# Edge projection of a graph layer: gathers five tiles ahead, reordered parts, and thirteen list sends moved to the softmax

## The chip, the cores and the metric

One Trainium2 chip, one core of it. The metric is the device time of one execution in microseconds (us); the smaller, the better. The engines are TensorE (PE; PEld is its weight load), VectorE (DVE), ScalarE (ACT), GpSimd (POOL) and SyncE (SP, which here only issues DMAs).

## The reference, cut to what matters

```python
# N = 10000 nodes, E = 2500 edges, D = 512, H = 8 heads of 64
x_norm = layernorm(x) * g + b
q, k, v = x_norm @ Wq + bq, x_norm @ Wk + bk, x_norm @ Wv + bv
scores = einsum('ehd,ehd->eh', q[src], k[dst]) * 64 ** -0.5 * edge_attr_8
e = exp(scores - segment_max(scores, src)[src])
att = e / (segment_sum(e, src)[src] + 1e-16)
values = segment_sum(att[:, :, None] * v[dst], src)
x1 = layernorm(x + x + (values @ W1 + b1) @ W2 + b2)
# twice, with node_vec as diagonal and edge_weight on the edges:
h = relu(diag * (x1 @ W0) + segment_sum(ew * (x1 @ W1c)[src], dst) + b)
out = layernorm(x1 + (h + x1) * 0.5)
```

## The kernel before

The kernel runs in parts, one after the other, with a barrier between the first ones (`end_part`): a start (weights split into a high and a low half, counts over all nodes, sort keys), the **projection**, the **softmax** over the edges of a source, the **attention** tiles, and then the two graph convolutions with the dense work of all nodes between them. The change lies in the projection and the softmax.

**Projection.** The 2500 edges are 20 tiles (`ET`) of 125 (`T`). For each tile the rows of x at the edge's source and at its destination are gathered from memory (`xg`, L266, two gathers), normalised (`stats` L362, `moments` L369, `deviation` L324 on ScalarE, `reciprocal` L375, `norm` L383, which writes `xh`), transposed on TensorE into `p_tp` (`turn`, L181), split into a high half on ScalarE (`high`, L316 and L317) and a low half on VectorE (`low`, L391), and multiplied with three weights, three matmuls of 512 columns for each of four blocks (L190, 36 in a tile: `p_q`, `p_k`, `p_v`). VectorE adds the biases (`q_rows` L405, `k_rows` L410, `v_rows` L418), GpSimd multiplies q and k (`multiply`, L275), VectorE sums that into scores (`scores` L426) and weighs them (`weigh` L432), and GpSimd sends the finished row to the place `rank_i` in the sorted table `by_src` (`send_row`, L281). ScalarE finds an edge's place among the 2500 with two passes over all keys (`rank_src` and `rank_dst`, L330), and `place` (L397) makes `rank_i` of it.

Beside that GpSimd writes a list of all nodes, `order`, by 79 (`NC`) indirect sends of 128 numbers each (`send_places`, L297). The attention and the dense work read it; nothing in the projection or the softmax does.

Each engine has its own program, in which step t holds parts for different tiles. GpSimd's step is `multiply(t-1)`, `fetch(t+4)`, `send_row(t-1)`, and then 4 or 5 list sends in steps 0 to 17. `xg` has four buffers. VectorE's step is `v_rows(t-1)`, `stats(t+3)`, `moments(t+3)`, `norm(t+2)`, `q_rows(t)`, `reciprocal(t+3)`, `place(t+1)`, `low(t+1)`, `scores(t-1)`, `weigh(t-1)`, `k_rows(t)`. ScalarE's is `deviation(t+3)`, `rank_src(t+1)`, `high(t+1)`, `rank_dst(t+1)`. TensorE's is q of tile t, `turn(t+1)`, k and v of tile t. q and k have two banks, v has one. The engines go at their own pace and meet only in semaphores: `send_row(t-1)` waits for `weigh(t-1)`, that for `multiply(t-1)`, that for `k_rows(t-1)`.

**Softmax.** GpSimd makes the low halves of three weights (`low`, L855) as ScalarE finishes their high halves (L868); VectorE runs two scans over all edges in between.

Of the kernel before, what the change touches and what calls it, by code (L numbers as in the profile page):

```python
# [35 lines left out]
P = 128  # L36
# [61 lines left out]
def at(part, a):  # L98

    if a.exists():  # L100
        part(a)
# [7 lines left out]
def build(nc, x, src, dst, attr, ew, node_vec, ln_g, ln_b, wq, bq, wk, bk, wv, bv, w1, b1, w2, b2,  # L109
# [86 lines left out]
    with whole:  # L196
# [19 lines left out]
        ones, before = sb("ones", [P, P]), sb("before", [P, P])  # L216


        with ExitStack() as ph:
# [29 lines left out]
            node_i, place_i = sb("node_i", [P, NC], I32), sb("place_i", [P, NC], I32)  # L249
            c_made, c_pos, c_list = sem("c_made"), sem("c_pos"), sem("c_list")  # L250
# [4 lines left out]
            def project_gpsimd(pool, ahead):  # L255
# [28 lines left out]
                def step(a):  # L284
                    at(multiply, a.later(-1))
                    at(fetch, a.later(4))
                    at(send_row, a.later(-1))
# [6 lines left out]
                def send_places(first, end):  # L294
                    for t in range(first, end):
                        alone(pool)
                        pool.indirect_dma_start(order, bass.IndirectOffsetOnAxis(ap=place_i[:, t:t + 1], axis=0), node_i[:, t:t + 1], None,  # L297
                                                bounds_check=bound["N"], oob_is_err=False).then_inc(c_list, 16)

                def step_all(a):  # L300
                    step(a)
                    if 0 <= a.c < ET - 2:
                        send_places(NC * a.c // (ET - 2), NC * (a.c + 1) // (ET - 2))
# [4 lines left out]
                pool.wait_ge(c_list, 16 * NC)  # L308

            def project_scalar(act, ahead):  # L310
# [33 lines left out]
                def step(a):  # L344
                    at(deviation, a.later(3))
                    at(rank_src, a.later(1))
                    at(high, a.later(1))
                    at(rank_dst, a.later(1))
# [8 lines left out]
            def project_vector(dve, ahead):  # L357
# [78 lines left out]
                def step(a):  # L436
                    at(v_rows, a.later(-1))
                    at(stats, a.later(3))
                    at(moments, a.later(3))
                    at(norm, a.later(2))  # L440
                    at(q_rows, a)
                    at(reciprocal, a.later(3))
                    at(place, a.later(1))
                    at(low, a.later(1))
                    at(scores, a.later(-1))
                    at(weigh, a.later(-1))
                    at(k_rows, a)

# [341 lines left out]
        with ExitStack() as ph:  # L790
# [8 lines left out]
            place_i = sb("fill_place_i", [T, ET], I32)  # L799
# [40 lines left out]
            def _(pool):  # L840
                nc.gpsimd.iota(place_i[:, :], [[P, ET]], base=0, channel_multiplier=1).then_inc(s_pos, 1)
# [15 lines left out]

                low(0)
                low(1)
                low(2)  # L860
# [34 lines left out]
            def _(dve):  # L895
# [33 lines left out]
                nc.vector.tensor_copy(place_f[:, :], place_i[:, :]).then_inc(s_f9, 1)  # L929
# [1474 lines left out]
```

## Time and profile before

| | us |
|---|---|
| median of 3 runs | 1208.08 |
| lowest and highest | 1204.1, 1211.77 |
| the profiled execution | 1205.97 |
| its span, first to last instruction | 1204.2 |

| engine | busy us | share of the span |
|---|---|---|
| PE | 1044.3 | 87% |
| PEld | 799.2 | 66% |
| DVE | 780.5 | 65% |
| POOL | 774.1 | 64% |
| ACT | 547.1 | 45% |

The profile is of one execution. Times in its rows count from the first instruction. Busy shares are means over parts with different limits: the projection runs from 46.8 to 265.1 us, the softmax from there to 308.0 us. Issuing an ordinary DMA isn't busy time, but GpSimd's indirect DMAs stand in its rows with the time it spends on them.

### The profile page before, as it was taken

What the parts mean: (1) busy time and instruction counts of PE and PEld (TensorE: products, weight loads), DVE (VectorE), ACT (ScalarE), POOL (GpSimd) and SP (SyncE); (2) the same over time, 40 slices, a digit from 0 to 9 for tenths busy, and PEclk for the clock granted to TensorE, in tenths of its full rate; (3) what the DMA queues carried; (4) which work ended last, traced back from release to release, by engine and by line L of the source; (5) the groups of instructions that cost most, each with busy time, mean ns of one, the idle gap of its engine ahead of it and who ended that gap; (6) DMA issues with size and microseconds to landing.
All of it is one profiled execution on the core that took longest, in us unless ns stands there. A gap on an engine that the chain in (4) does not pass through costs nothing. (4 is left out here: it accounts for less than half of the span.)

```text
span 1204.2 us, 15603 instructions
## 1 busy us (share of the span) xinstructions
PE 1044.3 (87%) x4756; PEld 799.2 (66%) x4756; DVE 780.5 (65%) x1811; ACT 547.1 (45%) x914; POOL 774.1 (64%) x757
## 2 busy tenths in 40 slices
PE   4698988966599999995799979999799899999983
PEld 2486776745478878871577757777577667776762
DVE  7766666647766676632677845555477766688874
ACT  3455555623244444431444533443344445577652
POOL 6268888733777856746866656655665575488872
PEclk9799999978699999995899989999899999999997
DMA  8522222110343345316654322222343476666781
GB/s 257 180 68 66 78 78 77 45 34 33 77 65 104 81 132 158 94 53 201 189 166 150 114 74 91 82 86 83 113 131 127 161 243 232 219 179 221 242 271 68
DMA packets 91702, 154.28 MB, mean 128 GB/s; under 512 B 36562, under 2 KB 36812, under 8 KB 91370
## 3 DMA queue, kind: packets, MB, share of 16 engines
q0 software_dynamic: 37200, 79.00, 22.4%
q1 hardware_dynamic: 53056, 71.79, 18.0%
q10 hardware_dynamic: 1364, 2.50, 0.8%
q8 instruction: 39, 0.64, 0.2%
q14 instruction: 43, 0.35, 0.1%
HBM read 102.07 MB, written 67.95 MB: 141 GB/s over the span
## 5 line engine op out<-in xcount | busy, mean ns | idle before, releaser
L190 PE MATMUL n_mm<-w_slot_hi,n_hi 128*128 128x512 f32 (+2 forms) x276 | 115.0, 417 | 1.2 <-DVE n_lo L2202 1.1
L1592 POOL DMA_INDIRECT out<-n_s,node_of x39 | 39.9, 1024 | 108.3 <-ACT n_s L1661 65.6
L190 PE MATMUL n_mm<-w_slot_lo,n_hi 128*128 128x512 f32 (+2 forms) x276 | 109.2, 396 | 0.0
L190 PE MATMUL n_mm<-w_slot_hi,n_lo 128*128 128x512 f32 (+2 forms) x276 | 109.0, 395 | 0.0
L330 ACT ACTIVATE waste<-key_row,key_col 125x2500 bf16<-125x2500 f32 x40 | 94.7, 2367 | 5.7 <-PEq L160 5.7
L297 POOL DMA_INDIRECT order<-node_i,place_i x79 | 78.0, 988 | 24.1 <-issue 24.1
L190 PE MATMUL n_mm<-w_dense_hi,n_hi 128*128 128x512 f32 x196 | 90.1, 460 | 2.6 <-DVE n_h L1715 2.6
L190 PE MATMUL n_mm<-w_dense_lo,n_hi 128*128 128x512 f32 x196 | 78.4, 400 | 0.0
L190 PE MATMUL n_mm<-w_dense_hi,n_lo 128*128 128x512 f32 x196 | 78.1, 398 | 0.0
L1586 POOL TENSOR_TENSOR n_xs<-n_xs,half_c 128x512 f32<-128x512 f32 (+1 forms) x59 | 76.3, 1294 | 2.3 <-DMA n_xs<-in_x,node_of 1.0
L1580 POOL DMA_INDIRECT n_xs<-in_x,node_of x59 | 59.5, 1009 | 17.1 <-issue 16.8
L2164 DVE SCALAR_TENSOR_TENSOR res<-dst_sum,neigh_b 126x512 f32<-126x512 f32 x40 | 27.6, 691 | 63.1 <-issue 32.8
L266 POOL DMA_INDIRECT xg<-in_x,edge_i x40 | 44.9, 1121 | 35.9 <-issue 34.0
L1633 ACT ACTIVATE n_x<-n_xs,n_rs 128x512 f32<-128x512 f32 (+1 forms) x59 | 48.1, 816 | 32.5 <-DVE n_rs L1692 32.5
L1959 POOL DMA_INDIRECT g_pair<-z_rows,dplace x40 | 43.3, 1083 | 28.0 <-issue 27.7
L1623 ACT ACTIVATE n_rs<-n_mv,eps 128x1 f32<-128x1 f32 (+1 forms) x59 | 17.3, 293 | 96.4 <-DVE n_mv L1680 96.1
L1698 DVE TENSOR_TENSOR n_lo<-n_tp,n_hi 128x512 fp32r<-128x512 f32 (+1 forms) x59 | 40.6, 688 | 31.2 <-ACT n_hi L1641 30.2
L2300 PE MATMUL dst_sum<-g_pair,dst_match 126*126 126x512 f32 x80 | 50.2, 713 | 11.5 <-ACT g_pair L2049 7.1
L190 PEld LDWEIGHTS n_mm<-w_slot_hi,n_lo 128*128 128x128 f32 (+2 forms) x276 | 51.5, 186 | 13.0
L190 PEld LDWEIGHTS n_mm<-w_slot_hi,n_hi 128*128 128x128 f32 (+2 forms) x276 | 51.6, 187 | 11.6 <-DVE n_lo L2202 1.9
L190 PEld LDWEIGHTS n_mm<-w_slot_lo,n_hi 128*128 128x128 f32 (+2 forms) x276 | 51.8, 188 | 9.6
L190 PE MATMUL p_q<-w_query_hi,p_hi 128*125 128x512 f32 x80 | 34.6, 432 | 23.5 <-DVE p_lo L391 16.7
(399 smaller groups left out, 3346.1 us busy)
## 6 DMA issues: line engine op xcount, KB each, us to landing
neigh<-res SPq DMA_DIRECT2D x60, 256.0 KB, 2.9
x_src<-x SPq DMA_DIRECT2D x20, 256.0 KB, 2.2
z_rows<-z SPq DMA_DIRECT2D x20, 256.0 KB, 2.9
z_rows<-res SPq DMA_DIRECT2D x20, 256.0 KB, 2.4
n_xs<-x_src SPq DMA_DIRECT2D x20, 256.0 KB, 3.9
x_mid<-n_x SPq DMA_DIRECT2D x19, 256.0 KB, 2.4
m_mid<-n_h SPq DMA_DIRECT2D x19, 256.0 KB, 2.7
n_xs<-x_mid SPq DMA_DIRECT2D x19, 256.0 KB, 3.1
```

Source lines behind the costliest of these rows:

```text
L190: last = nc.tensor.matmul(bank[0:m, :], a[:, k, 0:m], b[:, k, :], start=(n == 0), stop=(n == 3 * KC - 1))
L266: pool.indirect_dma_start(xg[j][b4][:, :], None, x, bass.IndirectOffsetOnAxis(ap=edge_i[:, j, a.t:a.t + 1], axis=0), bounds_check=bound["N ...
L297: pool.indirect_dma_start(order, bass.IndirectOffsetOnAxis(ap=place_i[:, t:t + 1], axis=0), node_i[:, t:t + 1], None, bounds_check=bound[" ...
L330: nc.scalar.activation(waste[:, j, :], key_row[:, j, :], ACT.Sign, scale=-1.0, bias=key_col[:, j, bass.ds(a.t, 1)], accum_out=sums[:, j, b ...
L1580: self.pool.indirect_dma_start(xs[b][0:m, :], None, x, bass.IndirectOffsetOnAxis(ap=node_of[0:m, c:c + 1], axis=0), bounds_check=self.node ...
L1586: nc.gpsimd.tensor_tensor(xs[b][0:m, :], xs[b][0:m, :], half_c[0:m, :], ALU.add).then_inc(n_y, 1)
L1592: self.pool.indirect_dma_start(out, bass.IndirectOffsetOnAxis(ap=node_of[0:m, c:c + 1], axis=0), s2[c % NS][0:m, :], None, bounds_check=se ...
L1633: nc.scalar.activation(x1s[c % 8][0:m, :], xs[c % NX][0:m, :], ACT.Identity, scale=rs[0][b][0:m, 1:2], bias=rs[0][b][0:m, 2:3])\
L1698: nc.vector.tensor_tensor(lo1[b][:, :, 0:m], chunks(tp1[:, :], m), hi1[b][:, :, 0:m].bitcast(F32), ALU.subtract)\
L1959: pool.indirect_dma_start(g[b][0:TC, :], None, z_rows if s.first else z2_rows, bass.IndirectOffsetOnAxis(ap=dplace[:, 2, t:t + 1], axis=0) ...
L2164: nc.vector.scalar_tensor_tensor(res[b][0:TC, :], sum_ps[t % NSUM][0:TC, :], 1.0 if s.first else 1.0 / 3.0, neigh_b[0:TC, s.c0:s.c0 + D], ...
L2300: nc.tensor.matmul(sum_ps[b][0:TC, :], match[t], g[bg][0:TC, :], start=True, stop=True).then_inc(s.sum, 1)
```

## The change

Four edits. GpSimd gathers rows of x one step earlier (`fetch(a.later(5))`), with tile 4 gathered ahead of the loop. ScalarE does `high` first in its step. VectorE does `low` right after `moments`, and `place` last. Of the 79 list sends 66 (`EARLY`) stay in the projection, now spread over all 20 steps (3 or 4 in each), and 13 go to the softmax: 4 ahead of its first `low`, 9 between its second and third, where the wait for all 79 now stands too. The two index tiles live longer for that, and one tile of the softmax gets another name.

```diff
@@ -214,6 +214,15 @@
         neigh_b = sb("neigh_b", [P, 2 * D])
         node_of = sb("node_of", [P, MID], I32)
         ones, before = sb("ones", [P, P]), sb("before", [P, P])
+        node_i, place_i = sb("node_i", [P, NC], I32), sb("place_i", [P, NC], I32)
+        c_list = nc.alloc_semaphore("c_list")
+        EARLY = 66
+
+        def send_places(pool, first, end, bound):
+            for t in range(first, end):
+                alone(pool)
+                pool.indirect_dma_start(order, bass.IndirectOffsetOnAxis(ap=place_i[:, t:t + 1], axis=0), node_i[:, t:t + 1], None,
+                                        bounds_check=bound, oob_is_err=False).then_inc(c_list, 16)
 
 
         with ExitStack() as ph:
@@ -246,8 +255,7 @@
             p_q, p_k, p_v, p_qk, p_sc, p_row = sem("p_q"), sem("p_k"), sem("p_v"), sem("p_qk"), sem("p_sc"), sem("p_row")
             p_rank = [sem("p_rank_src"), sem("p_rank_dst")]
             CE = 5
-            node_i, place_i = sb("node_i", [P, NC], I32), sb("place_i", [P, NC], I32)
-            c_made, c_pos, c_list = sem("c_made"), sem("c_pos"), sem("c_list")
+            c_made, c_pos = sem("c_made"), sem("c_pos")
             project_sems = list(part_sems)
             part_sems.clear()
             UN = 4
@@ -283,7 +291,7 @@
 
                 def step(a):
                     at(multiply, a.later(-1))
-                    at(fetch, a.later(4))
+                    at(fetch, a.later(5))
                     at(send_row, a.later(-1))
 
                 if ahead:
@@ -291,21 +299,15 @@
                         fetch(Tile(None, c, UN, ET))
                     return
 
-                def send_places(first, end):
-                    for t in range(first, end):
-                        alone(pool)
-                        pool.indirect_dma_start(order, bass.IndirectOffsetOnAxis(ap=place_i[:, t:t + 1], axis=0), node_i[:, t:t + 1], None,
-                                                bounds_check=bound["N"], oob_is_err=False).then_inc(c_list, 16)
-
                 def step_all(a):
                     step(a)
-                    if 0 <= a.c < ET - 2:
-                        send_places(NC * a.c // (ET - 2), NC * (a.c + 1) // (ET - 2))
+                    if 0 <= a.c < ET:
+                        send_places(pool, EARLY * a.c // ET, EARLY * (a.c + 1) // ET, bound["N"])
+                fetch(Tile(None, 4, UN, ET))
                 pool.wait_ge(c_pos, 1)
                 tiles(pool, step_all, ET, UN, after=1)
                 for b4 in range(4):
                     pool.wait_ge(sent_row[b4], 16 * (ET // 4))
-                pool.wait_ge(c_list, 16 * NC)
 
             def project_scalar(act, ahead):
                 def high(a):
@@ -342,9 +344,9 @@
                     at(high, a.later(1))
 
                 def step(a):
+                    at(high, a.later(1))
                     at(deviation, a.later(3))
                     at(rank_src, a.later(1))
-                    at(high, a.later(1))
                     at(rank_dst, a.later(1))
 
                 if ahead:
@@ -437,14 +439,14 @@
                     at(v_rows, a.later(-1))
                     at(stats, a.later(3))
                     at(moments, a.later(3))
+                    at(low, a.later(1))
                     at(norm, a.later(2))
                     at(q_rows, a)
                     at(reciprocal, a.later(3))
-                    at(place, a.later(1))
-                    at(low, a.later(1))
                     at(scores, a.later(-1))
                     at(weigh, a.later(-1))
                     at(k_rows, a)
+                    at(place, a.later(1))
 
                 def norms(a):
                     at(stats, a.later(3))
@@ -796,7 +798,7 @@
             key9 = m_all[0:T, KEYS:ET, :].rearrange("p t d -> p (t d)")[:, 0:E]
             val9 = sb("val9", [R, E])
             act_table = sb("exp_table", [1, 1])
-            place_i = sb("fill_place_i", [T, ET], I32)
+            fill_place_i = sb("fill_place_i", [T, ET], I32)
             run_ends = sb("run_ends", [T, ET])
             own, turn0 = sb("own", [T, ET + 1]), sb("turn0", [T, T])
             again = sb("again", [T, ET])
@@ -838,7 +840,7 @@
 
             @block.gpsimd
             def _(pool):
-                nc.gpsimd.iota(place_i[:, :], [[P, ET]], base=0, channel_multiplier=1).then_inc(s_pos, 1)
+                nc.gpsimd.iota(fill_place_i[:, :], [[P, ET]], base=0, channel_multiplier=1).then_inc(s_pos, 1)
                 nc.gpsimd.memset(last_row[:, :], 0.0).then_inc(s_pos, 1)
                 nc.gpsimd.memset(turn0[:, :], 0.0).then_inc(s_turn, 1)
                 pool.wait_ge(s_turn, 1)
@@ -855,8 +857,12 @@
                         last = nc.gpsimd.tensor_tensor(w[1][:, k, :], stage[i][:, k, :], w[0][:, k, :].bitcast(F32), ALU.subtract)
                     last.then_inc(s_lo, 1)
 
+                bound = pool.to_reg(N - 1)
+                send_places(pool, EARLY, EARLY + 4, bound)
                 low(0)
                 low(1)
+                send_places(pool, EARLY + 4, NC, bound)
+                pool.wait_ge(c_list, 16 * NC)
                 low(2)
 
             @block.scalar
@@ -926,7 +932,7 @@
 
                 dve.wait_ge(s_pos, 3)
                 dve.wait_ge(s_in, MOVED)
-                nc.vector.tensor_copy(place_f[:, :], place_i[:, :]).then_inc(s_f9, 1)
+                nc.vector.tensor_copy(place_f[:, :], fill_place_i[:, :]).then_inc(s_f9, 1)
                 nc.vector.tensor_copy(field9[:, :, 0:H], near[:, :, 0:H]).then_inc(s_f9, 1)
                 nc.vector.memset(own[:, ET:ET + 1], -1.0).then_inc(s_own, 1)
                 nc.vector.tensor_copy(own[:, 0:ET], near[:, :, SRC - WS]).then_inc(s_own, 1)
```

GpSimd in the projection, before, from `fetch(4)` of step 0 to the sends of step 3 (`qk` is the product of `qs` and `ks`, `xg` the gathered rows, `order` the node list; x4 counts equal instructions in a row):

```order
L266 DMA xg_0<-in_x,edge_i 128x512 x2
L297 DMA order<-node_i,place_i 10000x1 x4
L275 TENSOR_TENSOR qk<-qs,ks 125x512
L266 DMA xg_1<-in_x,edge_i 128x512 x2
L281 DMA by_src<-row,rank_i 2500x524
L297 DMA order<-node_i,place_i 10000x1 x4
L275 TENSOR_TENSOR qk<-qs,ks 125x512
L266 DMA xg_2<-in_x,edge_i 128x512 x2
L281 DMA by_src<-row,rank_i 2500x524
L297 DMA order<-node_i,place_i 10000x1 x5
```

The same place now:

```order
L274 DMA xg_0<-in_x,edge_i 128x512 x2
L274 DMA xg_1<-in_x,edge_i 128x512 x2
L224 DMA order<-node_i,place_i 10000x1 x3
L283 TENSOR_TENSOR qk<-qs,ks 125x512
L274 DMA xg_2<-in_x,edge_i 128x512 x2
L289 DMA by_src<-row,rank_i 2500x524
L224 DMA order<-node_i,place_i 10000x1 x3
L283 TENSOR_TENSOR qk<-qs,ks 125x512
L274 DMA xg_3<-in_x,edge_i 128x512 x2
L289 DMA by_src<-row,rank_i 2500x524
L224 DMA order<-node_i,place_i 10000x1 x3
```

Two pairs of gathers stand ahead of the first product, each later pair is one tile further on, and 3 sends stand where 4 or 5 stood.

GpSimd at the end of the projection and the start of the softmax, before:

```order
L297 DMA order<-node_i,place_i 10000x1 x5
L275 TENSOR_TENSOR qk<-qs,ks 125x512
L281 DMA by_src<-row,rank_i 2500x524
L275 TENSOR_TENSOR qk<-qs,ks 125x512
L281 DMA by_src<-row,rank_i 2500x524
L275 TENSOR_TENSOR qk<-qs,ks 125x512
L281 DMA by_src<-row,rank_i 2500x524
```

and now, from `multiply(17)` on; the last rows are the softmax, after the barrier:

```order
L283 TENSOR_TENSOR qk<-qs,ks 125x512
L289 DMA by_src<-row,rank_i 2500x524
L224 DMA order<-node_i,place_i 10000x1 x3
L283 TENSOR_TENSOR qk<-qs,ks 125x512
L289 DMA by_src<-row,rank_i 2500x524
L224 DMA order<-node_i,place_i 10000x1 x4
L283 TENSOR_TENSOR qk<-qs,ks 125x512
L289 DMA by_src<-row,rank_i 2500x524
```

```order
L850 AFFINE_SELECT last_row<-last_row 125x1
L224 DMA order<-node_i,place_i 10000x1 x4
L857 TENSOR_TENSOR w_lo<-w_raw,w_hi 128x512 x4
L857 TENSOR_TENSOR w_dense_lo<-w_raw,w_dense_hi 128x512 x4
L224 DMA order<-node_i,place_i 10000x1 x9
L857 TENSOR_TENSOR w_conv_lo<-w_raw,w_conv_hi 128x512 x4
```

The last two steps had no list sends and have 3 and 4 now; the softmax has 4 and 9.

VectorE in one step of the projection, before, from `moments` to `k_rows`:

```order
L369 BN_AGGR mv<-st 125x2 x2
L383 TENSOR_SCALAR xh_0<-xg_2,mv,rs 125x512 x2
L405 TENSOR_TENSOR qs<-p_q,q_bias 125x512
L375 RECIPROCAL rs<-rs 125x2
L397 TENSOR_SCALAR rank_i<-sums 125x1
L391 TENSOR_TENSOR p_lo_1<-p_tp,p_hi_1 128x4x125 x2
L426 TENSOR_REDUCE score<-qk 125x8
L432 SCALAR_TENSOR_TENSOR row<-score,attr_s 125x8
L410 TENSOR_TENSOR ks<-p_k,k_bias 125x512
```

and now:

```order
L371 BN_AGGR mv<-st 125x2 x2
L393 TENSOR_TENSOR p_lo_1<-p_tp,p_hi_1 128x4x125 x2
L385 TENSOR_SCALAR xh_0<-xg_2,mv,rs 125x512 x2
L407 TENSOR_TENSOR qs<-p_q,q_bias 125x512
L377 RECIPROCAL rs<-rs 125x2
L428 TENSOR_REDUCE score<-qk 125x8
L434 SCALAR_TENSOR_TENSOR row<-score,attr_s 125x8
L412 TENSOR_TENSOR ks<-p_k,k_bias 125x512
L399 TENSOR_SCALAR rank_i<-sums 125x1
```

`low` (`p_lo`) stands ahead of `norm` (`xh`), and `place` (`rank_i`) behind `k_rows`.

## Rows read from the trace of the kernel before

**Rows 1.** Projection: window; us, busy us of PE, PEld, DVE, ACT, POOL, PEclk, DMA, GB/s

```profile
46.80:265.10 218.30, 190.49 (x872) 150.36 (x872) 134.24 (x321) 117.69 (x135) 157.75 (x151) 0.96 0.25 81
```

**Rows 2.** Waits in the projection: us in total, times, longest us

```profile
DVE st L362 <- DMA xg<-in_x,edge_i: 26.1, 27, 2.0
...
PE p_q L190 <- DVE p_lo L391: 16.7, 12, 2.2
...
DVE rank_i L397 <- ACT waste L330: 18.2, 18, 1.4
...
DVE score L426 <- POOL qk L275: 11.4, 8, 4.9
```

**Rows 3.** GpSimd, timeline, two tiles: start us, us, instruction, [idle before <-releaser]

```profile
117.34 1.29 POOL L275 TENSOR_TENSOR qk<-qs,ks 125x512 f32<-125x512 f32 x1
...
118.80 1.09 POOL L266 DMA_INDIRECT xg<-in_x,edge_i  x1 [0.16 <-issue]
...
121.51 1.01 POOL L281 DMA_INDIRECT by_src<-row,rank_i  x1 [0.30 <-issue]
...
122.82 0.99 POOL L297 DMA_INDIRECT order<-node_i,place_i  x1 [0.31 <-issue]
...
127.65 1.31 POOL L275 TENSOR_TENSOR qk<-qs,ks 125x512 f32<-125x512 f32 x1
...
139.25 1.33 POOL L275 TENSOR_TENSOR qk<-qs,ks 125x512 f32<-125x512 f32 x1
```

**Rows 4.** TensorE, timeline: q of tiles 1 and 2, of tile 8, last matmul of v

```profile
58.23 0.40 PE L190 MATMUL p_q<-w_query_hi,p_hi 128*125 128x512 f32 x1
...
67.43 0.40 PE L190 MATMUL p_q<-w_query_hi,p_hi 128*125 128x512 f32 x1
...
129.73 0.63 PE L190 MATMUL p_q<-w_query_hi,p_hi 128*125 128x512 f32 x1 [2.18 <-DVE p_lo L391]
...
253.60 0.40 PE L190 MATMUL p_v<-w_attn_hi,p_lo 128*125 128x512 f32 x1
```

**Rows 5.** GpSimd, timeline: first row send, products of tiles 1, 15, 16, 17, 19, last send

```profile
67.26 1.01 POOL L281 DMA_INDIRECT by_src<-row,rank_i  x1 [6.29 <-DVE row L432]
...
73.42 1.32 POOL L275 TENSOR_TENSOR qk<-qs,ks 125x512 f32<-125x512 f32 x1
...
226.17 1.31 POOL L275 TENSOR_TENSOR qk<-qs,ks 125x512 f32<-125x512 f32 x1
...
235.56 1.31 POOL L275 TENSOR_TENSOR qk<-qs,ks 125x512 f32<-125x512 f32 x1
...
246.00 1.31 POOL L275 TENSOR_TENSOR qk<-qs,ks 125x512 f32<-125x512 f32 x1
...
254.55 1.27 POOL L275 TENSOR_TENSOR qk<-qs,ks 125x512 f32<-125x512 f32 x1
...
257.51 1.00 POOL L281 DMA_INDIRECT by_src<-row,rank_i  x1 [1.69 <-DVE row L432]
```

**Rows 6.** GpSimd, timeline: the low halves in the softmax

```profile
271.61 5.31 POOL L855 TENSOR_TENSOR w_lo<-w_raw,w_hi 128x512 fp32r<-128x512 f32 x4 [5.54 <-ACT w_hi L868]
...
276.88 5.03 POOL L855 TENSOR_TENSOR w_dense_lo<-w_raw,w_dense_hi 128x512 fp32r<-128x512 f32 x4
...
301.57 1.26 POOL L855 TENSOR_TENSOR w_conv_lo<-w_raw,w_conv_hi 128x512 fp32r<-128x512 f32 x1 [19.66 <-ACT w_conv_hi L868]
```

**Rows 7.** Tile order: ns min/median/max of a list send, and us to its landing

```profile
L297 POOL DMA_INDIRECT order<-node_i,place_i x79: 969/975/1237, 50.4 to 245.0; - x79
DMA to landing us min/median/max: 3.3/3.7/5.3
```

**Rows 8.** Groups of instructions: count, busy us, mean ns, idle before

```profile
L383 DVE TENSOR_SCALAR xh<-xg,mv,rs 125x512 f32<-125x512 f32 x34 | 19.8, 622 | 0.0
...
L405 DVE TENSOR_TENSOR qs<-p_q,q_bias 125x512 f32<-125x512 f32 x19 | 12.9, 678 | 0.1
...
L330 ACT ACTIVATE waste<-key_row,key_col 125x2500 bf16<-125x2500 f32 x40 | 94.7, 2367 | 5.7 <-PEq L160 5.7
```

## The prediction

> **What bounds the kernel now.** I read the busy times by window first. In the projection TensorE is busy for 190.49 of 218.30 us, and GpSimd for 157.75 with the short gaps around its DMAs left out [rows 1]. That names two candidates and decides nothing, so I went to the waits. VectorE waits 26.1 us for gathered rows, 18.2 us for ScalarE's rank passes and 11.4 us for GpSimd's products; TensorE waits 16.7 us for `low` [rows 2]. A reader might stop there and call it a pipeline that gathers too late. The timeline of GpSimd says why the rows are late: it has no idle time. From product to product it needs 10.31 us with 4 list sends and 11.60 with 5, and what stands as idle between its rows are the 0.16 and 0.30 us that belong to issuing a DMA [rows 3]. One list send is thus worth 1.29 us of GpSimd's queue, and a step without any is 5.15 us. TensorE, while nothing holds it up, goes from q of tile 1 to q of tile 2 in 9.20 us [rows 4]. GpSimd sets the pace of the projection, at 10.9 us a tile, and the waits of the others are how they see it.
>
> I check that claim by adding up GpSimd's queue. From product 1 (73.42) to product 15 (226.17) it has 14 steps and 62 sends: 14 x 5.15 + 62 x 1.29 = 152.1 us, measured 152.75 [rows 5]. Behind that there are no gathers left, and a step is 9.39 us with 4 sends and 10.44 with 5: 4.1 us and the sends [rows 5]. Its last row send starts at 257.51, 3.5 us after TensorE's last matmul (254.0) [rows 4, 5], and the softmax starts 7.6 us later.
>
> **The list sends, 13 fewer in the projection.** This is the term that moves the end. The first row send starts at 67.26, after GpSimd has waited 6.29 us for VectorE's row [rows 5]. With 3 sends instead of 4 behind it, 6.16 us to product 1 become 4.87. Taking 0.5 us for the later start (below), product 1 starts at 72.6. From there 13 steps with gathers and 43 sends: 13 x 5.15 + 43 x 1.29 = 122.4, with the 0.6 us by which the same sum fell short before 123.0, so product 14 at 195.6. The last five steps have no gathers and 3, 4, 3, 3, 4 sends: 5 x 4.1 + 17 x 1.29 = 42.4, product 19 at 238.0. From the last product to the last row send it is 2.96 us [rows 5]: 241.0 instead of 257.51, a gain of 16.5 us. The last two steps got 7 sends where none stood, which costs about 9 us of what the steps before them gain. That is in the sum.
>
> **The gathers, one step earlier.** Their number stays. Tile 4's pair and tile 5's stand ahead of product 0 now, where GpSimd waited for VectorE anyway. After the first row send 13 pairs are left instead of 14; the sum above has that, and it is worth 5.15 - 4.1 = 1.1 us. The 26.1 us of waits for rows should go altogether: the rows come a whole step sooner. But that time isn't gained, since GpSimd would still be the last to be ready, and VectorE's wait turns into one for `qk`. A gather waits for `norm(t+1)`, which VectorE does ahead of the `k_rows(t-1)` that GpSimd has waited for by then, so the deeper fetch adds no wait.
>
> **The other order on ScalarE and VectorE.** ScalarE's busy time is 117.69 us for 20 tiles and VectorE's 134.24 [rows 1], 5.9 and 6.7 us a tile against 9.4, so neither can set the pace by its work. `high` ahead of a rank pass saves the first row up to 2.37 us; `norm` and `q_rows` ahead of `scores` cost it up to 2 x 0.62 + 0.68 = 1.9 us [rows 8]. The first row send can so shift by -2.4 to +1.9; I take +0.5, because VectorE's wait for the rank pass was about 1 us at a time and not 2.4 [rows 2]. Later steps hide both behind GpSimd.
>
> **Does TensorE take over?** At 9.20 us it would start q of tile 19 at 58.23 + 18 x 9.20 = 223.8 and end by 233.0. GpSimd's products come on average every 9.4 us up to product 14, so it falls 3 us behind TensorE in that time. TensorE doesn't stop for it: product 14 at 195.6 is 9.8 us ahead of q of tile 17 (58.23 + 16 x 9.20 = 205.4), and VectorE needs about 5 us of that for `scores` up to the next `low`. So TensorE runs through, and the end is GpSimd's.
>
> **The 13 sends in the softmax.** GpSimd waits 5.54 us ahead of the first low half and 19.66 ahead of the third [rows 6]. Four sends are 4 x 1.29 = 5.2 us, nine are 11.6. The first four end inside the gap, the nine at 276.88 + 5.03 + 11.6 = 293.5 by the clock of before, their last landing 3.3 to 5.3 us after its issue [rows 7], before 298.8; the third low half begins at 301.57. I cost them at nothing. That cover is 0.3 us thick at the first place and 3 us at the second: each microsecond more at the second goes straight to the end of the softmax, the first has more room, as TensorE wants that half only 16 us later. Nearest rows for a higher price: the longest list send took 1.237 us against 0.975 [rows 7], 0.26 x 13 = 3.4 us in all.
>
> The Trainium skill speaks against this placing (SBUF — State Buffer, section "SBUF: two separate sides"): VectorE and GpSimd share a port pair which one of them holds for a whole instruction, and GpSimd can't write the descriptors of its DMAs while VectorE runs a fast copy or tensor_scalar. By that rule a send beside `norm` would wait for most of it; of 79 sends beside 36 such pairs of passes the median is 0.975 and the longest 1.237 us [rows 7], so the trace shows little of it. The section behind it ("A bandwidth-pool intuition that's wrong") has a DMA of about 620 ns become 3100 beside such a copy; if each of the thirteen met one, an estimate from that is 32 us in all, and the sum by it would be a loss.
>
> **The rivals.** (1) *TensorE sets the end.* If GpSimd's short steps were shorter than I add up, the last row send would follow TensorE's end by 3.5 us as before: 236.5, a gain of 21.0 us, 1187. Against it: the sum fits 14 steps to 0.6 us. (2) *`norm` meets the product.* `norm` now starts when `low` ends, which is about when GpSimd starts its product in the early steps. If each product waited for one of the two passes, 0.62 x 14 = 8.7 us, the gain would be 7.8 us: 1200. For it: both are new neighbours. Against: they drift apart by the step. (3) *The time comes back in the softmax.* The sends take the DMA queues while the source fields are loaded, or end behind the third low half. Fully exposed, 13 x 1.29 = 16.8 us eat the gain: 1208, the change has moved work and saved nothing. Against: the two gaps. (4) *Slower: TensorE's clock.* After a gap of 2.18 us a matmul took 0.63 instead of 0.40 us [rows 4], the level of 1.2 instead of 2.4 GHz. If a projection without gaps were granted the low level, a tile would cost 36 x 0.23 = 8.3 us more. TensorE has 241.0 - 236.5 = 4.5 us of room and the gain is 16.5, so from (4.5 + 16.5) / 8.3 = 2.5 tiles on the kernel is slower; with 5 such tiles it is 1229. Against: 0.96 was granted in this stage [rows 1], and the low level follows a gap.
>
> **How the numbers follow.** The profiled execution took 1205.97 us; less 16.5 is 1189.5. The median of the three runs is 1208.08, so the forecast is 1191.6. About 1% (12 us) is what a measurement of this kernel can tell from no change. Chances: the forecast, a gain of 13 to 19 us, 0.60; rival 1 0.12; rival 2 0.15, a third of it above 12 us; rival 3, a gain between 0 and 12, 0.10; rival 4 0.03. Faster by over 1%: 0.60 + 0.12 + 0.05 = 0.77; within 1%: 0.20; slower: 0.03. The range reaches down to rival 1 with 2 us for the spread of runs, 1185, and up to rival 2, 1201; the most of rival 3 and rival 4 are left out.
>
> **What the changed profile would show.** VectorE's wait for gathered rows near zero, a wait for `qk` in its place. GpSimd solid from the first row send on, 9.0 us with 3 sends and 10.3 with 4. TensorE without gaps between tiles 1 and 19, every 9.2 us. The last row send near 241, 8 us after TensorE's last matmul, not 3.5. In the softmax the four sends end by 5.3 us after the small setup, the third low half waits for ScalarE as before, and the stage keeps its 43 us. I am wrong if product-to-product times exceed that sum (rival 2), if GpSimd waits for rows in the middle of the stage (rival 1), or if the softmax is longer than 44 us (rival 3).

## The result, and the profile after

| | before | after |
|---|---|---|
| median, us | 1207.27 (8 runs) | 1199.74 (8 runs) |
| lowest and highest | 1204.1, 1211.77 | 1197.65, 1201.62 |
| the profiled execution, and its span | 1205.97, 1204.2 | 1200.4, 1198.7 |

The ratio is 0.9937 [0.9917, 0.9956]: 7.5 us faster, inside the range, against a forecast gain of 16.5 us. The projection came within 2.6 us of the sum at its last row send. The softmax got 5.0 us longer.

**The projection.** The waits of the changed kernel between 47 and 250 us; the columns are those of [rows 2].

```profile
DVE score L428 <- POOL qk L283: 36.5, 14, 7.8
...
POOL by_src L289 <- DVE row L434: 16.4, 7, 6.3
```

VectorE's wait for gathered rows and TensorE's wait for `low` [rows 2] are gone, and VectorE's wait for GpSimd's product has grown from 11.4 to 36.5 us. On GpSimd's timeline stand the first row send, the products of tiles 1, 14 and 19, and the last row send, which answer to [rows 5].

```profile
67.85 1.01 POOL L289 DMA_INDIRECT by_src<-row,rank_i  x1 [6.29 <-DVE row L434]
...
72.75 1.33 POOL L283 TENSOR_TENSOR qk<-qs,ks 125x512 f32<-125x512 f32 x1
...
197.41 1.33 POOL L283 TENSOR_TENSOR qk<-qs,ks 125x512 f32<-125x512 f32 x1
...
240.57 1.30 POOL L283 TENSOR_TENSOR qk<-qs,ks 125x512 f32<-125x512 f32 x1
243.56 1.01 POOL L289 DMA_INDIRECT by_src<-row,rank_i  x1 [1.69 <-DVE row L434]
```

Forecast were 72.6, 195.6, 238.0 and 241.0 us for the three products and the last row send; measured are 72.75, 197.41, 240.57 and 243.56. TensorE's last matmul of v starts at 232.46, against 253.60 [rows 4]. Its second row here stands for the 20 small transposes in the softmax, spoken of below.

```profile
232.46 0.39 PE L190 MATMUL p_v<-w_attn_hi,p_lo 128*125 128x512 f32 x1
...
287.79 4.36 PE L1031 MATMUL three_bank<-ident,top 9*125 9x9 f32 x20 [2.63 <-DVE top L957]
```

The same transposes before:

```profile
301.45 2.34 PE L1025 MATMUL three_bank<-ident,top 9*125 9x9 f32 x20 [2.66 <-DVE top L951]
```

**The softmax.** From its first load (`src_fields`) to the attention's first (`vrow`) it took 42.8 us before (265.14 to 307.98) and 47.8 us now (251.42 to 299.25). GpSimd's timeline, against [rows 6]: the first of four list sends, two low halves, six of the nine sends, and the third low half.

```profile
252.77 1.00 POOL L224 DMA_INDIRECT order<-node_i,place_i  x1 [0.41 <-issue]
...
257.90 5.31 POOL L857 TENSOR_TENSOR w_lo<-w_raw,w_hi 128x512 fp32r<-128x512 f32 x4 [0.31 <-ACT w_hi L874]
263.17 5.12 POOL L857 TENSOR_TENSOR w_dense_lo<-w_raw,w_dense_hi 128x512 fp32r<-128x512 f32 x4
268.40 0.98 POOL L224 DMA_INDIRECT order<-node_i,place_i  x1
...
272.25 3.94 POOL L224 DMA_INDIRECT order<-node_i,place_i  x1 [0.30 <-issue]
276.50 0.97 POOL L224 DMA_INDIRECT order<-node_i,place_i  x1 [0.30 <-issue]
277.77 5.36 POOL L224 DMA_INDIRECT order<-node_i,place_i  x1 [0.31 <-issue]
283.43 5.09 POOL L224 DMA_INDIRECT order<-node_i,place_i  x1 [0.30 <-issue]
...
290.09 0.97 POOL L224 DMA_INDIRECT order<-node_i,place_i  x1 [0.30 <-issue]
292.27 4.96 POOL L857 TENSOR_TENSOR w_conv_lo<-w_raw,w_conv_hi 128x512 fp32r<-128x512 f32 x4 [1.21 <-DMA order<-node_i,place_i]
```

The four sends ahead of the first low half cost nothing: it starts 6.5 us into the stage, as before. The third low half no longer waits for ScalarE, as it did in [rows 6], but for its own list sends: the nine take from 268.40 to 291.06, 22.7 us instead of 11.6. Six of the nine last 0.97 or 0.98 us, and three last 3.94, 5.36 and 5.09. VectorE's timeline shows what ran beside them.

```profile
271.82 2.75 DVE L949 TENSOR_TENSOR m_all<-m_all 9x2499 f32<-9x2499 f32 x1
274.61 1.45 DVE L951 TENSOR_SCALAR gap<-m_all 9x2501 f32<-9x2501 f32 x1
...
277.00 5.35 DVE L955 TENSOR_TENSOR_SCAN m_all<-gap,val 9x2500 f32<-9x2500 f32 x1
282.38 5.35 DVE L957 TENSOR_TENSOR_SCAN top<-gap,m_all 9x2500 f32<-9x2500 f32 x1
...
292.19 0.32 DVE L963 TENSOR_TENSOR below<-src_fields,three_bank 125x160 f32<-125x160 f32 x1 [2.68 <-PE three_bank L1031]
```

L949 compares neighbouring keys (`m_all` with itself), L951 makes `gap` of that, and L955 and L957 are the two scans. The send at 277.77 ends at 283.13, 0.78 us after the first scan; the one at 283.43 ends at 288.52, 0.79 us after the second. The send at 272.25 ends 1.62 us after the compare, and 0.13 us after the `gap` instruction behind it. The send at 276.50, begun half a microsecond ahead of a scan, is over in 0.97 us although the scan runs beside its second half. Over all 79 list sends the row that answers to [rows 7] has a longest of 5.359 us, where it was 1.237:

```profile
L224 POOL DMA_INDIRECT order<-node_i,place_i x79: 966/984/5359, 53.2 to 290.1; - x79
```

ScalarE's part of the third high half is this row, and ends at 287.86:

```profile
285.69 2.17 ACT L874 ACTIVATE w_conv_hi<-w_raw 128x512 fp32r<-128x512 f32 x4
```

So the third low half began 292.27 - 287.86 = 4.4 us late. The rest of the 5.0 us lies behind that low half: from its end to the attention it takes 2.02 us instead of 1.48. In all eight kernels with thirteen list sends in the softmax this stretch is 2.01 to 2.03 us, in the five with none, seven or eight of them 1.46 to 1.61 (e1, e3, e4 and e11 below, and before). Why is open. VectorE's small copies beside the low half are not the reason: in e9 below VectorE is done at 290.40, ahead of that low half, and the stretch is 2.03.

### The profile page after: what moved, and what is told of

Read it like the earlier page. It is cut to its first block and busy times, and to the rows that moved or that the text cites. A ratio compares the mean times of both kernels' runs of the same rounds, so it can differ in the third digit from the quotient of the medians.

```text
span 1198.7 us, 15605 instructions
## 1 busy us (share of the span) xinstructions
PE 1044.1 (87%) x4756; PEld 803.9 (67%) x4756; DVE 776.0 (65%) x1811; ACT 547.3 (46%) x914; POOL 787.7 (66%) x757
## 5 line engine op out<-in xcount | busy, mean ns | idle before, releaser
L224 POOL DMA_INDIRECT order<-node_i,place_i x79 | 90.3, 1142 | 24.9 <-issue 24.8
L1586 POOL DMA_INDIRECT n_xs<-in_x,node_of x59 | 59.4, 1007 | 17.2 <-issue 16.8
L2306 PE MATMUL dst_sum<-g_pair,dst_match 126*126 126x512 f32 x80 | 50.3, 715 | 11.6 <-ACT g_pair L2055 7.1
L190 PEld LDWEIGHTS n_mm<-w_slot_hi,n_lo 128*128 128x128 f32 (+2 forms) x276 | 51.7, 187 | 12.9
L190 PEld LDWEIGHTS n_mm<-w_slot_hi,n_hi 128*128 128x128 f32 (+2 forms) x276 | 51.7, 187 | 11.4 <-DVE n_lo L2208 1.8
L1430 DVE TENSOR_TENSOR a_lo_x<-a_tp_x,a_hi_x 128x500 fp32r<-128x500 f32 x20 | 13.6, 680 | 63.5 <-ACT a_hi_x L1315 63.5
```

The lines of the kernel that those rows point to most:

```text
L190: last = nc.tensor.matmul(bank[0:m, :], a[:, k, 0:m], b[:, k, :], start=(n == 0), stop=(n == 3 * KC - 1))
L1586: self.pool.indirect_dma_start(xs[b][0:m, :], None, x, bass.IndirectOffsetOnAxis(ap=node_of[0:m, c:c + 1], axis=0), bounds_check=self.node ...
L2306: nc.tensor.matmul(sum_ps[b][0:TC, :], match[t], g[bg][0:TC, :], start=True, stop=True).then_inc(s.sum, 1)
```

## The experiments

The question was why the nine sends took twice their time. The theory: VectorE's instructions with two operands in SBUF (compare and scans) hold off GpSimd's work on an indirect DMA until they end. Rivals: sends are slow in this stage whatever VectorE does (busy queues, late landings, a third low half that waits for 79 landings); any long VectorE instruction does it, whatever memory it reads; or the loss is TensorE's clock, since the transposes (L1031) took 4.36 us where they took 2.34 before. The second question was what each part of the change is worth. "Softmax" below is counted as above, "attention" is where it ends, and "rows" is the time from the first row send to the last. The last column is the kernel before, measured together with the run.

| run | rows, us | last row send | softmax, us | attention | median, us | before beside it |
|---|---|---|---|---|---|---|
| before | 190.3 | 257.51 | 42.8 | 307.98 | 1207.27 | |
| after | 175.7 | 243.56 | 47.8 | 299.25 | 1199.74 | 1207.27 |
| e1_all_in_projection | 189.4 | 258.24 | 42.7 | 309.32 | 1208.77 | 1206.39 |
| e2_sends_moved_only | 182.9 | 249.92 | 47.8 | 305.26 | 1204.95 | 1206.39 |
| e3_seven_in_softmax | 183.3 | 251.48 | 42.6 | 302.21 | 1202.79 | 1206.39 |
| e4_sends_in_the_waits | 172.6 | 239.81 | 42.7 | 290.73 | 1190.79 | 1206.39 |
| e5_sends_after_scans | 176.3 | 245.50 | 56.3 | 309.63 | 1211.0 (one) | 1207.47 (one) |
| e6_scan_reads_psum | 176.3 | 243.09 | 48.8 | 299.70 | 1198.6 (one) | 1207.47 (one) |
| e7_scan_pieces_sbuf | 175.7 | 243.59 | 49.1 | 300.50 | 1202.1 (one) | 1207.47 (one) |
| e8_scans_one_sbuf_operand | 175.7 | 241.91 | 43.4 | 293.17 | 1190.15 (one) | 1208.44 |
| e9_scans_repeated_sbuf | 175.7 | 242.14 | 47.7 | 297.73 | 1197.46 (one) | 1208.44 |
| e10_gathers_only_order_kept | 175.9 | 243.51 | 47.8 | 299.18 | 1200.27 (one) | 1208.44 |
| e11_eight_in_softmax | 168.5 | 237.67 | 42.9 | 288.69 | 1187.45 | 1208.44 |

After and e5 to e9 have the same projection, word for word, and yet their last row sends lie up to 3.6 us apart (241.91 to 245.50). That spread arises ahead of the first row send, which starts between 66.19 and 69.22 us; from there to the last one it is 175.7 to 176.3 us in all six. So two kernels are compared below by the columns "rows" and "softmax". A difference of up to 3.6 us between two single executions in the columns "last row send", "attention" or "median" can be chance.

**e1_all_in_projection.** All 79 list sends stay in the projection, the rest of the change is kept.

```diff
-        EARLY = 66
+        EARLY = NC
-                send_places(pool, EARLY, EARLY + 4, bound)
-                send_places(pool, EARLY + 4, NC, bound)
```

> The changed kernel with all 79 list sends in the projection (spread over its 20 steps) and none in the softmax; gathers and orders as changed. Theory (GpSimd's queue sets the projection, the sends in the softmax are held off there): 13 x 1.29 = 16.8 us come back in the projection and 5.0 us go from the softmax, which is 43 us again, so about 1211 us, no faster than the kernel before. Rival (the gain comes from gathers and orders): stays near 1200 us. Rival (GpSimd's queue sets it but the softmax loss is something else): 1216 us.

Measured: ratio 1.001 [0.9987, 1.0032]. The softmax is back at 42.7 us, and VectorE's waits for rows are gone here too, yet from the first to the last row send it takes 189.4 us against 190.3. Fetching earlier and the new order give a microsecond at most while GpSimd has the same queue.

**e2_sends_moved_only.** The sends are moved; gathers run four tiles ahead and the parts stand in the old order.

```diff
-                    at(fetch, a.later(5))
+                    at(fetch, a.later(4))
-                fetch(Tile(None, 4, UN, ET))
...
-                    at(low, a.later(1))
+                    at(place, a.later(1))
+                    at(low, a.later(1))
-                    at(place, a.later(1))
```

> The kernel before with the 13 sends moved and nothing else: gathers four ahead, both old orders. Theory: the queue of GpSimd is as short as in the changed kernel but for one pair of gathers, and rows arrive late in some steps; the last row send some 0 to 5 us later than in the changed kernel, 1200 to 1205 us. Rival (the gathers and orders carry the gain): 1208 us or more.

Measured: ratio 0.9986 [0.9969, 1.0004], 1.4 us faster at the median, which can't be told from no change. The softmax is again 47.8 us. In the projection the last row send comes at 249.92, 6.4 us later than in the changed kernel, where 0 to 5 had been expected; from the first row send on it is 7.2 us more. Its waits between 47 and 250 us:

```profile
POOL by_src L289 <- DVE row L433: 21.7, 11, 6.2
...
DVE st L363 <- DMA xg<-in_x,edge_i: 16.0, 20, 1.5
```

GpSimd waits 21.7 us in 11 places for VectorE's row, where the changed kernel has 16.4 in 7, and VectorE waits 16.0 us for gathered rows. Once GpSimd's queue is shorter, the gathers do set the pace.

**e10_gathers_only_order_kept.** The changed kernel with the old orders on ScalarE and VectorE, gathers five tiles ahead: the diff of e2 without its `fetch` lines.

> The changed kernel with both old orders of ScalarE and VectorE, but gathers five ahead and the 13 sends in the softmax. The softmax starts at 257.5 with the sends alone moved and at 251.4 in the changed kernel. Theory (the earlier gather carries the difference, since VectorE waits for rows before the products): 252 to 253 us. Rival (the order carries it): 256 us or later.

Measured: last row send 243.51, against 243.56 in the changed kernel. From the first row send on it is 175.9 us against 175.7, and 182.9 in e2. So the order of parts is worth nothing that shows, and the earlier gather is worth 7.0 us (6.1 at the attention's start).

**e3_seven_in_softmax.** Four sends ahead of the first low half and three behind the second, 72 in the projection.

```diff
-        EARLY = 66
+        EARLY = NC - 7
```

> The changed kernel with 72 sends in the projection and 7 in the softmax: 4 ahead of the first low half and 3 behind the second, where VectorE has no instruction with two operands in SBUF yet. Theory: the 7 take 1.0 us each, the third low half starts when ScalarE is done (no wait for a send), the softmax is 43 to 45 us instead of 47.9; the projection is 6 x 1.29 = 7.7 us longer; 1202 us. Rival (the softmax is longer for TensorE's clock, or for any send in it): softmax stays at 47 to 48 us, 1207 us.

Measured: ratio 0.9963 [0.9946, 0.998]. GpSimd's timeline, the last of the three sends and the third low half:

```profile
279.14 0.97 POOL L224 DMA_INDIRECT order<-node_i,place_i  x1 [0.30 <-issue]
295.75 4.93 POOL L857 TENSOR_TENSOR w_conv_lo<-w_raw,w_conv_hi 128x512 fp32r<-128x512 f32 x4 [15.64 <-ACT w_conv_hi L874]
```

The three sends end at 280.1, where the compare has only begun (279.59), the longest of all 79 lasts 1.107 us, and the third low half waits for ScalarE again. The stage has its 42.6 us. The six sends that went back cost 183.3 - 175.7 = 7.6 us in the projection, 1.3 us each. So it is not the softmax as such that makes a send dear, nor the number of landings it waits for.

**e5_sends_after_scans.** The nine sends wait until both scans are done.

```diff
                 low(1)
+                pool.wait_ge(s_top, 1)
                 send_places(pool, EARLY + 4, NC, bound)
```

> The changed kernel, but GpSimd waits for the end of VectorE's second scan before the nine sends. Theory (a send is held off while VectorE works on two operands in SBUF): all nine take 0.97 to 1.1 us, though they come later; the softmax is about 55 us. Rival (the sends fill up their DMA queue): three or more of the nine still take 4 to 5 us.

Measured: the stage is 56.3 us long. First and last of the nine, and the third low half:

```profile
290.27 0.98 POOL L224 DMA_INDIRECT order<-node_i,place_i  x1 [20.15 <-DVE top L958]
...
300.51 0.97 POOL L224 DMA_INDIRECT order<-node_i,place_i  x1 [0.30 <-issue]
302.69 4.92 POOL L857 TENSOR_TENSOR w_conv_lo<-w_raw,w_conv_hi 128x512 fp32r<-128x512 f32 x4 [1.21 <-DMA order<-node_i,place_i]
```

All nine last 0.97 to 0.99 us, in the same stage and with the same 79 landings awaited, and the last one still costs the low half 1.2 us for its landing. The slowness belongs to what VectorE runs.

**e6_scan_reads_psum** and **e7_scan_pieces_sbuf.** To let the first scan read one operand from PSUM it had to be cut into five pieces of 500. e6 has the pieces with that operand in PSUM, e7 the same pieces with both in SBUF.

```diff
+                for m in range(NB):
+                    dve.wait_ge(s_piece, m)
+                    lo_, hi_ = QT * T * m, QT * T * (m + 1)
+                    nc.vector.tensor_tensor_scan(run[:, lo_:hi_], gap[:, lo_:hi_], wide[:, m, :],
...
-                pe.wait_ge(s_ev2, 1)
+                pe.wait_ge(s_run, NB)
```

(e7 reads `val9[:, lo_:hi_]` in place of `wide[:, m, :]`.)

> The first scan is cut into five pieces of 500 columns, each of which reads one operand from PSUM and one from SBUF; TensorE's third product waits for the last piece, since it writes one of those banks. The second scan is as before. Theory: the send beside the first scan takes 1.0 us, the one beside the second scan still 5. Rival (any long instruction of VectorE or the scan as such holds sends off): the send beside the first scan is still stretched by a piece or more.

> The same five pieces and the same waits, but both operands from SBUF. Theory: sends beside the pieces are stretched, each to the end of a piece (1.1 us) or of several, since the next piece follows at once; 2 us or more each. Rival: same sends as with the operand in PSUM.

Measured: every send beside the pieces took 0.97 us in e6, and nearly so in e7. The send in e6 that begins 0.77 us into the first piece:

```profile
276.99 0.97 POOL L224 DMA_INDIRECT order<-node_i,place_i  x1 [0.30 <-issue]
```

The send at the same place in e7 and the two behind it, and VectorE in e7:

```profile
277.76 1.19 POOL L224 DMA_INDIRECT order<-node_i,place_i  x1 [0.30 <-issue]
279.26 0.98 POOL L224 DMA_INDIRECT order<-node_i,place_i  x1 [0.30 <-issue]
280.55 0.98 POOL L224 DMA_INDIRECT order<-node_i,place_i  x1 [0.30 <-issue]
```

```profile
276.99 1.18 DVE L959 TENSOR_TENSOR_SCAN m_all<-gap,val 9x500 f32<-9x500 f32 x1
278.20 5.09 DVE L959 TENSOR_TENSOR_SCAN m_all<-gap,m_all,val 9x500 f32<-9x500 f32 x4
```

The send at 277.76 takes 1.19 us and ends 0.78 us after the first piece, as a held one does; the one in e6 takes 0.97. The later sends of e7 can't tell the two apart. Behind a held send the next begins 0.78 + 0.30 = 1.1 us after the end of a piece, a piece comes every 1.28 us, so it begins 0.2 us before the end of the next piece. Held until 0.8 us after that end, it lasts its usual 0.98 us all the same: the one at 279.26 ends at 280.24, and its piece by 279.45. The expected 2 us or more each was a miss. Cutting the scan nearly frees the sends by itself, the pair differs by a fifth of a microsecond in one send, and that is too little to settle whether memory or length does it. No send began beside the second scan of e6, so that half of its expectation stayed untested. Both gained nothing in time, as the third low half waited for ScalarE 10.9 and 10.7 us, behind a TensorE product that now had to wait for the scan's pieces.

**e8_scans_one_sbuf_operand** and **e9_scans_repeated_sbuf.** Both scans stay whole. Their first operand becomes one number repeated 2500 times, in e8 from PSUM, in e9 from SBUF. So both leave the borders between the sources out of the segment maximum.

```diff
-                nc.vector.tensor_tensor_scan(run[:, :], gap[:, 0:E], val9[:, :], 0.0, ALU.add, ALU.max)...
+                nc.vector.tensor_tensor_scan(run[:, :], three[0:R, 440:441].to_broadcast([R, E]), val9[:, :], ...   # e8
+                nc.vector.tensor_tensor_scan(run[:, :], gap[:, 0:1].to_broadcast([R, E]), val9[:, :], ...           # e9
```

> The changed kernel, but both scans of the softmax take a repeated single value from PSUM instead of the gap row, so each reads only one operand from SBUF; each stays one instruction over 2500 columns. This leaves the borders between sources out of the segment maximum. Theory (two operands in SBUF hold a send off): the two sends that took 5.36 and 5.09 us beside the scans take 1.0 us now; the one beside the compare of the keys (3.94) stays. Rival (the length of the instruction, or any reading of SBUF, holds it off): both still take about 5 us.

> As the run before, but the repeated value comes from SBUF; it leaves out the same part of the segment maximum. Theory: both long sends are back, 5.1 to 5.4 us. Rival (the repeated value, not its memory, frees the send): 1.0 us.

GpSimd in e8: the send beside the compare, the first and the last of the four beside the scans, the third low half. Then VectorE in e8, `gap` and the two scans.

```profile
270.55 3.85 POOL L224 DMA_INDIRECT order<-node_i,place_i  x1 [0.30 <-issue]
...
275.97 0.97 POOL L224 DMA_INDIRECT order<-node_i,place_i  x1 [0.30 <-issue]
...
279.80 0.97 POOL L224 DMA_INDIRECT order<-node_i,place_i  x1 [0.30 <-issue]
286.23 4.93 POOL L857 TENSOR_TENSOR w_conv_lo<-w_raw,w_conv_hi 128x512 fp32r<-128x512 f32 x4 [5.45 <-ACT w_conv_hi L874]
```

```profile
272.81 1.45 DVE L951 TENSOR_SCALAR gap<-m_all 9x2501 f32<-9x2501 f32 x1
...
275.20 5.34 DVE L955 TENSOR_TENSOR_SCAN m_all<-three_bank,val 9x2500 f32<-9x2500 f32 x1
280.58 5.35 DVE L957 TENSOR_TENSOR_SCAN top<-three_bank,m_all 9x2500 f32<-9x2500 f32 x1
```

The same in e9:

```profile
270.80 3.90 POOL L224 DMA_INDIRECT order<-node_i,place_i  x1 [0.30 <-issue]
...
276.27 5.37 POOL L224 DMA_INDIRECT order<-node_i,place_i  x1 [0.30 <-issue]
281.95 5.08 POOL L224 DMA_INDIRECT order<-node_i,place_i  x1 [0.30 <-issue]
...
290.79 4.91 POOL L857 TENSOR_TENSOR w_conv_lo<-w_raw,w_conv_hi 128x512 fp32r<-128x512 f32 x4 [1.21 <-DMA order<-node_i,place_i]
```

```profile
275.51 5.35 DVE L955 TENSOR_TENSOR_SCAN m_all<-gap,val 9x2500 f32<-9x2500 f32 x1
280.89 5.35 DVE L957 TENSOR_TENSOR_SCAN top<-gap,m_all 9x2500 f32<-9x2500 f32 x1
```

TensorE's transposes in e9:

```profile
286.30 2.34 PE L1031 MATMUL three_bank<-ident,top 9*125 9x9 f32 x20 [2.63 <-DVE top L957]
```

The scans last 5.34 or 5.35 us in both, with the same shape and the same operation, and the send at 275.97 in e8 begins as long after its scan's start as the one at 276.27 in e9 (0.8 us). With the repeated number in PSUM it takes 0.97 us, and so do the three behind it; with it in SBUF 5.37, and the next, beside the second scan, 5.08. (The sends of e8 were through before its second scan, so only the first scan is compared in both.) The softmax is 43.4 us in e8 and 47.7 in e9. The device times, 1190.15 and 1197.46, are of one execution each. The send beside the compare, which was left alone, is long in both (3.85 and 3.90). This settles the cause for the scans: not the length of VectorE's instruction by itself, but where its operands lie. For the compare it is argued from the likeness and was not tried. It also rules the clock out, because e9's transposes ran at 2.34 us and the stage was still 47.7 us long.

**e4_sends_in_the_waits.** Seven sends in the softmax as in e3. The 72 of the projection aren't spread evenly: four stand ahead of the first row send and one ahead of each of the last six, where GpSimd waited 6.29 and 1.69 us for VectorE's row.

```diff
-        EARLY = 66
+        EARLY = NC - 7
+        AHEAD_OF_ROW = {1: 4, 15: 1, 16: 1, 17: 1, 18: 1, 19: 1, 20: 1}
+        BEHIND_ROW = {c: 3 for c in range(15)} | {c: 4 for c in range(15, 19)} | {19: 1}
...
```

> 72 sends in the projection and 7 in the softmax as in the run before, but ten of the 72 stand ahead of a row send, where GpSimd waits for VectorE: four in step 1 (it waited 6.29 us there) and one in each of steps 15 to 20 (1.69 us each); 3 behind each row send up to step 14, 4 in steps 15 to 18, 1 in step 19. Theory: the ten cost nothing, GpSimd is at TensorE's pace of 9.2 us, the last row send starts near 237 instead of 243.6, and the softmax is 43 to 45 us: 1189 to 1192 us. Rival (TensorE or VectorE is slowed by the denser sends): 1197 us or more.

Measured: ratio 0.9869 [0.9838, 0.9901]; the last row send comes at 239.81, not near 237, and from the first row send on it is 172.6 us, 10.7 us less than in e3 with the same number of sends. Ten sends in waits that were there anyway would be 12.9 us; GpSimd still waited 1.8 us for the row twice (at 196.56 and 207.01), where the queue had been expected to be full.

**e11_eight_in_softmax.** One more send to the softmax, begun ahead of the first scan, and five ahead of the first row send.

```diff
+        EARLY = NC - 8
+        AHEAD_OF_ROW = {1: 5, 15: 2, 16: 2, 17: 1, 18: 1, 19: 1, 20: 1}
...
+                send_places(pool, EARLY + 4, EARLY + 7, bound)
+                pool.wait_ge(s_gap, 1)
+                send_places(pool, EARLY + 7, NC, bound)
```

> The kernel with sends in the waits, with 71 sends in the projection and 8 in the softmax. The eighth is sent between VectorE's gap row and its first scan. 5 sends ahead of the row in step 1, 2 in steps 15 and 16, 1 in 17 to 20; none behind the row of step 19. Theory: the last row send is 1.5 to 3 us earlier than 239.8, the softmax stays at 42.7 us, 1188 to 1190 us. Rival (the eighth send is caught by the scan, and the tail is set by VectorE): 1191 us or more.

GpSimd: the last row send, the eighth send, the third low half.

```profile
237.67 0.99 POOL L291 DMA_INDIRECT by_src<-row,rank_i  x1 [0.52 <-issue]
...
270.98 0.97 POOL L226 DMA_INDIRECT order<-node_i,place_i  x1 [4.72 <-DVE gap L957]
282.15 4.93 POOL L861 TENSOR_TENSOR w_conv_lo<-w_raw,w_conv_hi 128x512 fp32r<-128x512 f32 x4 [10.21 <-ACT w_conv_hi L880]
```

Measured: ratio 0.9839 [0.9818, 0.986], the fastest median of all, though its interval overlaps that of e4. The eighth send starts 0.20 us ahead of the scan (271.18) and takes 0.97 us. The softmax keeps 42.9 us.

## Why the prediction missed the size

- **The 13 sends in the softmax, "I cost them at nothing": this step failed.** It cost 5.0 us, 4.4 of them as the nine sends outlasted ScalarE's high half. The cover was reckoned from idle time on GpSimd alone; what VectorE ran under it was not looked up. The bound of 3.4 us came from sends beside `norm`, an instruction with one tensor operand, while beside these nine stood a compare and two scans with two operands in SBUF. Those three sends lasted 14.4 us instead of 2.9. e5, e8 and e9 show it for the scans. The prediction had named the sign of this, a softmax longer than 44 us.
- **The Trainium skill's rule was dismissed on the wrong rows.** A pass of `norm` lasts 0.5 to 0.6 us, so a send held by it is hardly longer: six list sends beside `norm` in the changed kernel last 1.10 to 1.18 us, and each ends 0.39 or 0.40 us after `norm`. That says nothing of what an instruction of 5.35 us does. (The prediction's "36 such pairs of passes" are 20 pairs, two passes for each of 20 tiles.) The page of the Trainium skill (SBUF — State Buffer, section "SBUF: two separate sides") counts an operation with two SBUF inputs among those that take the shared port pair for a whole instruction, "only against a GpSimd op that reads SBUF". The trace agrees for the scans: 5.36 and 5.09 us with two SBUF operands, 0.97 with one in PSUM (e8). As a price per send the 3100 ns that the prediction took from the Trainium skill was no measure here: a send held by a scan ends 0.8 us after the scan's end, and so lasted 5.09 to 5.37 us.
- **The rivals.** Rival 3's second half came true: the sends ended behind the third low half's time, by a mechanism it didn't have, and for 5 of its 16.8 us. That the measured 1199.74 lies inside the range is luck: the range reached up to 1201 for rival 2, and rival 2 isn't what happened. Rival 2 saw the meeting but on the wrong side. GpSimd's product keeps 1.33 us, and it is `norm` that stretches, from 1.05 us for its two passes (at 83.03) to 2.36, where VectorE has time to spare. VectorE beside the product of 92.51:

```profile
92.24 2.36 DVE L385 TENSOR_SCALAR xh<-xg,mv,rs 125x512 f32<-125x512 f32 x2
```

- Rival 1 didn't come: TensorE's last matmul ends 10.7 us ahead of the last row send. Rival 4 neither: TensorE went from tile to tile every 9.21 us.
- **The projection's sum** was 2.6 us short and the way to the softmax 0.2 us longer, 13.7 us instead of 16.5. Of that, 1.7 us lie in the 13 steps with gathers: six list sends beside `norm` last 1.10 us and more instead of 0.98, and a row send in the early steps starts after 0.44 us instead of 0.30. Another 0.9 us is a single issue gap, 1.21 us ahead of the list send at 235.72.
- **The gathers, "worth 1.1 us", were under-sized.** They are worth 7.0 us once the sends are gone (e2 against e10) and, together with the order, 0.9 us without that (e1 against before). The prediction took GpSimd to be last whatever the gathers did. The sum is the same, since it was worked out for both edits together, but its shares were wrong.
- **The order, +0.5 us at the first row send:** it starts at 67.85 with the new order and at 67.65 with the old one (e10), which is nothing within a spread of 3.0 us.

Then 13.7 - 5.0 = 8.7 us at the attention's start. In the one profiled execution 5.5 us of that remain at the end, in the medians 7.5. In the seven kernels of the table with several runs the median less the attention's start is between 898.8 (e11) and 900.6 us (e3), 899.3 before and 900.5 after. A microsecond or so may be lost behind the softmax; that stays open.

## What to carry to other kernels

Time that an engine spends idle covers moved work only if the work is as cheap there as where it stood: look at what the other engines run in that stretch, and in what memory its operands lie. Work that nobody waits for is cheapest in waits that its own engine has already: ten sends placed there took 10.7 us off the stretch between the first and the last row send (e3 to e4), thirteen moved out of the stage 13.7 us of it, of which the softmax took 5.1 back (e1 to the changed kernel). A price taken beside a short instruction is no bound for the same work beside a long one, if what it waits for is that instruction's end. When an edit pays only after another (here the gathers after the sends), test each of them on top of the other, not only alone.

## What the runs showed of the hardware

- An indirect DMA of GpSimd that begins while VectorE runs a scan over 9 x 2500 with two SBUF operands lasts until 0.78 to 0.80 us after it (after, e2, e9, e10); begun 0.2 or 0.5 us before the scan, it takes its 0.97 us (e11, after). With one operand in PSUM it isn't held (e8, e6). Beside SBUF pieces of 1.2 us the sends of e7 take 0.97 to 1.19 us, held or not.
- A short instruction with one tensor operand slows a send a little: from 0.98 to 1.10 to 1.18 us beside `norm`. The long one of 1.45 us (`gap`) seems to do more: the send begun beside the compare ended 0.13 or 0.14 us after `gap` in all of after, e2, e6, e7, e8, e9 and e10, and not 0.8 us after the compare. That was not tried by itself.
- TensorE's granted clock was 0.50, the level of 1.2 GHz, during the 20 transposes of the changed kernel, and they took 4.36 us:

```profile
287.80:292.10 4.30, 4.30 (x20) 4.25 (x20) 1.71 (x3) 0.07 (x1) 2.65 (x3) 0.50 0.02 0
```

The gap ahead of them was 2.63 us. Before, after one of 2.66 us, they took 2.34 us at a granted clock of 1.00. e2 and e10 had the slow ones too and all the others the fast ones, e9 after a gap of 2.63 us; what decides it is open.
